# Attention scores from two float32r parts of queries and keys, in one 50-row matmul each

### What is the reference?

```python
heads = lambda w_: (h @ w_.T).reshape(B, T, HEADS, HD).transpose(0, 2, 1, 3)
q = _rms(heads(wq), qn_w)
k = _rms(heads(wk), kn_w)
v = heads(wv)
scores = jnp.einsum('bhqd,bhkd->bhqk', q, k) * HD ** (-0.5)
causal = jnp.tril(jnp.ones((T, T), bool))
scores = jnp.where(causal[None, None], scores, -jnp.inf)
attn = jax.nn.softmax(scores, axis=-1)
ao = jnp.einsum('bhqk,bhkd->bhqd', attn, v).transpose(0, 2, 1, 3).reshape(B, T, C) @ wo.T
```

### Which lines change?

Queries and keys are cut into two float32r parts in place of three bfloat16 ones, so VectorE leaves out one subtraction and one cast for each. The products are hi\*hi, hi\*lo and lo\*hi: 48 rows, with the two rows of the maximum 50, which fit one half of the array. A score is one matmul instead of a 64-row and a 34-row one that accumulate. The maxima's matmul has 48 float32r rows in place of 64 bfloat16 ones; the mask added to it stays bfloat16. The row of ones is made from row 32 on, so the third part of k is loaded behind it, and its waits are counted anew. The parts take 4 bytes an element in DRAM and on chip, and there are 2 stored and 3 loaded copies in place of 3 and 6.

```diff
-        part = {n: sb(n + "_part", [128, 3, HALVES, COLS], BF16) for n in "qk"}
+        part = {n: sb(n + "_part", [128, 2, HALVES, COLS], F32R) for n in "qk"}
...
                     ve.tensor_copy(hi, raw[n][:, :, :]).then_inc(front_step.sem, front_step.up())
                     dve.wait_ge(front_step.sem, front_step.at(t))
-                    ve.tensor_tensor(raw[n][:, :, :], raw[n][:, :, :], hi, ALU.subtract
-                                     ).then_inc(front_step.sem, front_step.up())
-                    dve.wait_ge(front_step.sem, front_step.at(t))
                     yield 13 + 3 * i
-                    ve.tensor_copy(mid, raw[n][:, :, :]).then_inc(front_step.sem, front_step.up())
-                    dve.wait_ge(front_step.sem, front_step.at(t))
-                    ve.tensor_tensor(lo, raw[n][:, :, :], mid, ALU.subtract).then_inc(s_cut.sem, 1)
+                    ve.tensor_tensor(lo, raw[n][:, :, :], hi, ALU.subtract).then_inc(s_cut.sem, 1)
...
-PARTS_Q, PARTS_K = (0, 0, 1, 1, 0, 2), (0, 1, 0, 1, 2, 0)
-MAIN = 4
-REST = 2 * AD + 2
+PARTS_Q, PARTS_K = (0, 0, 1), (0, 1, 0)
+PRODUCT_ROWS = len(PARTS_Q) * AD
+SCORE_ROWS = PRODUCT_ROWS + 2
...
                     for r, k in enumerate(parts):
                         src = io[n + "_dram"][k, b, u * 64:u * 64 + 64, tok].rearrange("(i y d) t -> y d i t", y=2, d=AD)
+                        if n == "k" and r == 2 and it < B:
+                            sp.wait_ge(s_kones, ones_made(it, c))
...
-                        rows = rows_of(h0, 64)
+                        rows, products = rows_of(h0, 64), rows_of(h0, PRODUCT_ROWS)
                         for i in range(heads):
                             last = mm(out[:, width * i:width * i + width],
-                                      qa[b][rows, 0, qc, h0 // 2 + i, 128 * (qt % 4):128 * (qt % 4) + 128],
-                                      ka[b][rows, 0, h0 // 2 + i, 512 * kc:512 * kc + width], start=True, stop=kc != qc,
-                                      tile_position=(rows.start, 0), skip_group_check=True)
+                                      qa[b][products, qc, h0 // 2 + i, 128 * (qt % 4):128 * (qt % 4) + 128],
+                                      ka[b][products, h0 // 2 + i, 512 * kc:512 * kc + width], start=True, stop=kc != qc,
+                                      tile_position=(products.start, 0), skip_group_check=True)
...
-                for part, n in enumerate((64, REST)):
-                    for y in range(2):
-                        rows = rows_of(y, n)
-                        last = mm(sc[x][:, y, off:512], ka[b][rows, part, x, 128 * j:128 * j + 128],
-                                  qa[b][rows, part, qc, x, off:512], start=part == 0, stop=part == 1,
-                                  tile_position=(rows.start, 0), skip_group_check=True)
+                for y in range(2):
+                    rows = rows_of(y, SCORE_ROWS)
+                    last = mm(sc[x][:, y, off:512], ka[b][rows, x, 128 * j:128 * j + 128],
+                              qa[b][rows, qc, x, off:512], start=True, stop=True,
+                              tile_position=(rows.start, 0), skip_group_check=True)
```

More of the change, by code:

```diff
@@ L209, in recurrent_phase @@
         s_w = sig("weights", 1, 16 * NWT)
-        s_x, s_parts = sig("x_in", 1, 32), sig("parts_stored", 1, 16 * 24)
+        s_x, s_parts = sig("x_in", 1, 32), sig("parts_stored", 1, 16 * 16)
         s_var, s_std, s_xn, s_mix = sig("var", 1), sig("std", 1), sig("xn", 1), sig("mixed", 6)
@@ L226, in recurrent_phase @@
         s_store = sig("s_stored", 1, 32)
-        front_step, back_step, tail_step = sig("dve_front_step", 15), sig("dve_back_step", 5), sig("dve_tail_step", 2)
+        front_step, back_step, tail_step = sig("dve_front_step", 11), sig("dve_back_step", 5), sig("dve_tail_step", 2)
         s_base = sig("transposed_base", 2)
@@ L253, in store_parts @@
                     sp.sem_inc(s_passed, 1)
-                    for k in range(3):
+                    for k in range(2):
                         for h in range(HALVES):
@@ L257, in store_parts @@
                                 sp.dma_start(io[n + "_dram"][k, b, 128 * h:128 * h + 128, bass.ds((t + 1) * TT, TT)],
-                                             part[n][:, k, h, TT * b:TT * b + TT]).then_inc(s_parts.sem, 16)
+                                             part[n][:, k, h, TT * b:TT * b + TT].bitcast(FP32)).then_inc(s_parts.sem, 16)
             def store_s(t):
@@ L824, in front @@
                 for i, n in enumerate("qk"):
-                    hi, mid, lo = (part[n][:, k, :, :] for k in range(3))
+                    hi, lo = (part[n][:, k, :, :] for k in range(2))
                     dve.wait_ge(s_rqk.sem, s_rqk.at(t, i + 1))
@@ L1053, in attention_phase @@
         arena = keep["arena"]
-        qa = [arena[:, 0:4 * T].rearrange("p (n c h t) -> p n c h t", n=2, c=QC, h=2), sb("qa1", [128, 2, QC, 2, 512], BF16)]
-        ka = [arena[:, 4 * T:8 * T].rearrange("p (n h t) -> p n h t", n=2, h=2), sb("ka1", [128, 2, 2, T], BF16)]
+        qa = [arena[:, 0:4 * T].bitcast(F32R).rearrange("p (c h t) -> p c h t", c=QC, h=2), sb("qa1", [128, QC, 2, 512], F32R)]
+        ka = [arena[:, 4 * T:8 * T].bitcast(F32R).rearrange("p (h t) -> p h t", h=2), sb("ka1", [128, 2, T], F32R)]
         v_st = [sb(f"v_st{b}", [128, KTS, 4, 32]) for b in range(B)]
@@ L1063, in attention_phase @@
         m = sb("m", [128, QC, 16])
-        mrow = sb("mrow", [16, QC, 2, 128], BF16)
+        mrow = sb("mrow", [16, QC, 2, 128], F32R)
         ps = keep["ps"]
@@ L1081, in attention_phase @@
         last_unit = {e[1:3]: k for k, e in enumerate(entries) if e[0] == "U"}
-        s_load = [[sig(f"loaded{b}{c}", 1, 16 * 24).sem for c in range(QC)] for b in range(B)]
+        s_load = [[sig(f"loaded{b}{c}", 1, 16 * 12).sem for c in range(QC)] for b in range(B)]
         s_mload = [[sig(f"m_loaded{b}{c}", 1, 16 * 4).sem for c in range(QC)] for b in range(B)]
@@ L1098, in attention_phase, with ones_made @@
         block = ctx.enter_context(nc.Block())
+        def ones_made(it, c):
+            return 8 if it else (2, 4, 6, 6)[c]
         @block.sync
@@ L1107, in load @@
                     sp.wait_ge(s_pv, (it - B) * NS + FIRST_STEP[3] + 4 * c + 4)
-                for to, n, parts in ((ka[b][:, :, :, tok], "k", PARTS_K), (qa[b][:, :, c, :, :], "q", PARTS_Q)):
+                for to, n, parts in ((qa[b][:, c, :, :], "q", PARTS_Q), (ka[b][:, :, tok], "k", PARTS_K)):
                     for r, k in enumerate(parts):
                         src = io[n + "_dram"][k, b, u * 64:u * 64 + 64, tok].rearrange("(i y d) t -> y d i t", y=2, d=AD)
+                        if n == "k" and r == 2 and it < B:
+                            sp.wait_ge(s_kones, ones_made(it, c))
                         for y in range(1 if it == 0 and c < 2 else 2):
-                            at_row = 64 * y + AD * (r % MAIN)
-                            sp.dma_start(to[at_row:at_row + AD, r // MAIN, :, :], src[y]).then_inc(s_load[b][c], 16)
+                            at_row = 64 * y + AD * r
+                            sp.dma_start(to[at_row:at_row + AD, :, :].bitcast(FP32), src[y]).then_inc(s_load[b][c], 16)
             def load_rows(it, c):
@@ L1120, in load_rows @@
                     for y in range(2):
-                        at_row = 64 * y + 2 * AD + k
-                        sp.dma_start(qa[b][at_row:at_row + 1, 1, c, :, :].rearrange("o h (q t) -> o (h q) t", t=128),
-                                     mrow[8 * y:8 * y + 8, c, k, :]).then_inc(s_mload[b][c], 16)
+                        at_row = 64 * y + PRODUCT_ROWS + k
+                        sp.dma_start(qa[b][at_row:at_row + 1, c, :, :].bitcast(FP32).rearrange("o h (q t) -> o (h q) t", t=128),
+                                     mrow[8 * y:8 * y + 8, c, k, :].bitcast(FP32)).then_inc(s_mload[b][c], 16)
             def store(it, c):
@@ L1171, in ones @@
                 for y in range(2):
-                    at_row = 64 * y + 2 * AD
-                    nc.gpsimd.memset(ka[b][at_row:at_row + 2, 1, :, tok], 1.0).then_inc(s_kones, 1)
+                    nc.gpsimd.memset(ka[b][64 * y + 32:64 * y + SCORE_ROWS, :, tok].bitcast(FP32), 1.0).then_inc(s_kones, 1)
             ones(0, slice(0, 512))
             pool.wait_ge(s_kones, 2)
+            ones(0, slice(512, 1024))
+            pool.wait_ge(s_kones, 4)
             for b in range(B):
@@ L1181, in _ @@
             pool.wait_ge(s_vst[0], 1)
-            ones(0, slice(512, T))
-            pool.wait_ge(s_kones, 4)
+            ones(0, slice(1024, T))
+            pool.wait_ge(s_kones, 6)
             values(1)
@@ L1186, in _ @@
             ones(1, slice(0, T))
-            pool.wait_ge(s_kones, 6)
+            pool.wait_ge(s_kones, 8)
             pool.wait_ge(s_one, 1)
@@ L1236, in maxima @@
                         if (qt, h0) == (4 * qc, 0) and kc == 0:
-                            pe.wait_ge(s_load[b][qc], 384 * (u + 1))
```

(23 more changed lines are left out.)

### Where does the old version spend its time?

One profiled execution on the slowest core, in us unless ns is written; L12 is line 12 of the kernel. 1 busy time (PEld: TensorE's weight loads), 2 busy tenths in 40 slices (PEclk: granted clock), 3 DMA queues, 4 the chain that ended last, 5 costly groups with the idle time before them and its releaser, 6 DMA issues. The chain is left out here.

```text
span 2620.9 us, 70945 instructions
## 1 busy us (share of the span) xinstructions
PE 2411.6 (92%) x28128; PEld 1743.3 (67%) x28128; DVE 1925.4 (73%) x3789; ACT 1276.5 (49%) x1940; POOL 189.2 (7%) x362
## 2 busy tenths in 40 slices
PE   5989889999888887699999999999999999999999
PEld 4777777777777776233333334333369999999999
DVE  6877777777777775598888888898746565656565
ACT  3333333333333331146676666676764545455454
POOL 0000000000000000302011011111350000000000
PEclk9999999999999999599999999999999999999999
DMA  2000011000000000212111121120220101010100
GB/s 79 14 23 22 23 26 27 23 22 22 22 23 22 23 18 19 54 44 78 33 51 45 34 55 37 35 62 6 70 77 26 38 22 40 21 40 20 40 22 27
DMA packets 144248, 90.48 MB, mean 35 GB/s; under 512 B 74688, under 2 KB 136768, under 8 KB 143872
## 3 DMA queue, kind: packets, MB, share of 16 engines
q1 hardware_dynamic: 141008, 79.92, 11.1%
q0 software_dynamic: 1840, 6.03, 0.7%
q10 hardware_dynamic: 1152, 0.79, 0.1%
HBM read 57.02 MB, written 29.36 MB: 33 GB/s over the span
## 5 line engine op out<-in xcount | busy, mean ns | idle before, releaser
L1412 DVE TENSOR_REDUCE a_mx<-ps 128x1 f32<-128x512 f32 (+3 forms) x1152 | 688.8, 655 | 111.5 <-PE ps L1245 56.4
L1388 ACT ACTIVATE a_pt<-ps 128x1024 f32<-128x1024 f32 (+3 forms) x640 | 540.0, 896 | 314.5 <-PE ps L1263 313.8
L1284 PE MATMUL ps<-a_pt,a_v_st 128*32 128x512 f32 (+3 forms) x2560 | 304.0, 547 | 1.1 <-POOL a_pt L1198 1.0
L1980 DVE TENSOR_TENSOR e_h_lo<-v_all,e_h_hi 128x512 fp32r<-128x512 f32 x208 | 151.0, 727 | 157.4 <-ACT e_h_hi L1830 154.5
L1263 PE MATMUL ps<-arena 64*128 64x512 bf16 (+7 forms) x1280 | 197.4, 353 | 19.6 <-ACT a_pt L1388 9.7
L1240 PE MATMUL ps<-arena 64*128 64x512 bf16 (+3 forms) x640 | 196.8, 364 | 18.8 <-DMA arena<-q_scratch 11.6
L1263 PE MATMUL ps<-a_qa,a_ka 64*128 64x512 bf16 (+7 forms) x1280 | 188.7, 352 | 15.2 <-ACT a_pt L1388 9.7
L1240 PE MATMUL ps<-a_ka,a_qa 64*128 64x512 bf16 (+3 forms) x640 | 186.9, 352 | 2.4 <-DVE a_mx L1412 1.1
L1828 ACT ACTIVATE v_all<-ps 128x512 f32<-128x512 f32 x176 | 104.4, 593 | 128.1 <-PE ps L1716 124.9
L1240 PEld LDWEIGHTS ps<-arena 64*128 64x128 bf16 x640 | 58.4, 96 | 161.1 <-DVE a_mx L1412 129.2
L1240 PEld LDWEIGHTS ps<-a_ka,a_qa 64*128 64x128 bf16 x640 | 57.7, 95 | 145.0 <-DVE a_mx L1412 124.7
(11 more groups left out here) (338 smaller groups left out, 5668.6 us busy)
## 6 DMA issues: line engine op xcount, KB each, us to landing
v_all<-o_scratch SPq DMA_DIRECT2D x256, 32.0 KB
o_scratch<-a_o_sb SPq DMA_DIRECT2D x31, 256.0 KB, 2.5
q_scratch<-r_q_part SPq DMA_DIRECT2D x192, 32.0 KB, 1.5
k_scratch<-r_k_part SPq DMA_DIRECT2D x192, 32.0 KB, 1.5
a_ka<-k_scratch SPq DMA_DIRECT2D x192, 32.0 KB, 1.8
a_qa<-q_scratch SPq DMA_DIRECT2D x192, 32.0 KB, 1.8
arena<-k_scratch SPq DMA_DIRECT2D x180, 32.0 KB, 1.9
arena<-q_scratch SPq DMA_DIRECT2D x180, 32.0 KB, 1.8
```

Of the source, the lines that this page charges most:

```text
L1284: last = mm(po[32 * h:32 * h + 32, off:512], v_st[b][:, j, h, :], pt[h // 2][g % 2][:, h % 2, off:512], start=(j == 0), stop=(j == 4 * qc ...
L1388: nc.scalar.activation(pt[x][g % 2][:, :, off:512], sc[x][:, :, off:512], ACT.Exp).then_inc(s_p[x], 1)
L1412: ve.tensor_reduce(mx[:, place_of(h0):place_of(h0) + heads, qt, kc], pm[:, k % RING, 0:heads * width].rearrange("p (h w) -> p h w", h=head ...
L1980: ve.tensor_tensor(lo[dst][:, o:o + 2, :], tmp[m % 2][:, :, :], hi[dst][:, o:o + 2, :], ALU.subtract).then_inc(s_lo.sem, s_lo.up())
```

### How long did it take before?

| | |
|---|---|
| time, median of 3 runs | 2629.74 us (2621.84 to 2636.45) |
| span of the profiled execution | 2620.9 us |
| PE busy | 2411.6 us (92%) |
| DVE busy | 1925.4 us (73%) |
| ACT busy | 1276.5 us (49%) |
| mean granted TensorE clock | 0.978 |

### Did it help?

Run time went up by 3.9%.

| | before | after |
|---|---|---|
| time, median of 4 runs each | 2633.09 us | 2736.1 us |
| ratio | | 1.0391 (95% interval 1.0354 to 1.0427) |
| span of the profiled execution (its time) | 2620.9 us | 2727.7 us (2729.43 us) |
| PE busy | 2411.6 us | 2526.3 us |
| DVE busy | 1925.4 us | 1894.2 us |

The kernel became 3.9% slower. The first exponential of the attention, which ends the recurrent stage and its handover, started at 1084 us before and at 1091 us after. The steps up to the start of the last exponential took 843 us before and 942 us after, and what follows 694 and 695 us. So nearly all of the loss lies in the attention's steps.

A forecast was written before the change was run, and what follows sets the result against it. The prediction took TensorE and VectorE as both nearly full in the attention, with VectorE becoming the bound; 2630 - 85 (attention) - 12 (recurrent stage) gave about 2533 us. It predicted 2535 us, 8 in 10 between 2485 and 2605.

The forecast's parts named there:

- The claim that TensorE and VectorE bound the attention: Attention stage: both engines run nearly full, TensorE 190.68 and VectorE 171.73 us of a 200 us stretch.
- TensorE, without the second score matmul, would be busy for some 80% of the stage: Attention stage: TensorE would drop from 95% to some 80% busy, and VectorE becomes the bound.
- VectorE's idle share, 28 us of 200, could largely come back: Attention stage: at most about 125 us over some 900 us could come back; two thirds, 85 us, counted.
- The claim that float32r isn't dearer by the column: Attention matmuls: float32r costs about the same as bfloat16, 281 against 272 ns for 256 columns.
- the sum: Whole kernel: 2630 - 85 (attention) - 12 (recurrent stage) gives about 2533 us.
- The way to the other side: Attention: float32r matmuls in the two 64-row halves don't overlap, kernel takes about 2720 us; slower given 0.10.
- The 12 us from VectorE's dropped operations in the recurrent stage: Recurrent stage: VectorE loses 36 us of subtractions and casts; a third, 12 us, counted as TensorE is busier.

### Why was the prediction wrong?

**The main cause.** The kernel is 103 us slower because the matmuls of the row maxima became float32r. With these matmuls alone turned back to bfloat16 (the upper halves of the same words), and scores, stored parts and their transfers left in float32r, the kernel took 2638.7 us in place of 2736.1. The rest of the change nearly cancels: with bfloat16 everywhere, two parts and one matmul a score it took 2606.8 us, so taking the second score matmul and the third part away is worth 23 us against 2630 before, and turning all but the maxima to float32r costs 32 us. The steps of this ladder are -23, +32 and +97 us (they add up to 106 and not 103 us, as the kernel before took 2633 us beside the change and 2630 us beside these runs).

**How the maxima cost it.** In part by a longer loop. A regular step has 512 queries and four full maxima, which VectorE reduces from three banks; the last maximum of a step waits for a bank, and in TensorE's order the sums and the next step's first maximum come behind it. A float32r weight load lasts 183 ns where nothing disturbs it, a bfloat16 one 93 ns. Where it stands directly before its matmul, the matmul is about 0.1 us later, and that happens twice in the loop. The regular step grew from 2.49 us, four gapless reductions of 0.62 us, to 2.70 us, with VectorE idle 0.22 us in each. Over the 245 steps that ran at 2.4 GHz in both kernels that is 29 us. With bfloat16 maxima the step is 2.51 us. With half the columns reduced it is 2.44 us, shorter by what one reduction saves, so VectorE is in the loop. That it is the load and not another property of float32r is read from the starts and durations in the trace; no run changed the load alone.

In larger part by the clock. Of the attention's steps 235 us ran at 1.2 GHz, against 40 us before. Most of that, 162 us, lies in the first seven steps of the iterations, which begin with four diagonal, ever narrower ones; behind the first iteration, which begins at 1.2 GHz in both kernels, none lost the clock there before, and six of seven did after. In the fifth iteration TensorE did 154 matmuls there in 14.8 us before, at a granted clock of 1.00, and 128 in 22.3 us after, at 0.56. The 62 steps that lost the clock cost 70 us more than before. With the score matmuls issued twice in all diagonal steps and the first two of each group of queries, 69 us at 1.2 GHz were left and the kernel was 44 us faster, for all the added work. With bfloat16 maxima 95 us were left, and with bfloat16 everywhere 76 us. So the missing matmul without float32r maxima doesn't bring the clock down that far, nor does float32r with more score matmuls in those steps; the two together do. Why they do stays open; with the doubled matmuls, too, the fifth iteration lost the clock at its head.

**The claim that TensorE and VectorE bound the attention** was right. Two steps drawn from it were not. One is that TensorE, without the second score matmul, would be busy for some 80% of the stage: with bfloat16 everywhere it was 752 of 822 us, 91%, and 51 us less than before, though the removed matmuls' rows show 109.5 us busy for one batch alone; most of their busy time must have lain over that of other matmuls. The other is that VectorE's idle share, 28 us of 200, could largely come back when TensorE gets less to do, 85 us in all. In the regular steps VectorE had no idle time; its idle share came from other steps. With bfloat16, where nothing else is dearer, the removed matmul brought 23 us instead of 85. An average over the stage hid two kinds of steps.

**The claim that float32r isn't dearer by the column, and so that the matmuls that stay keep their cost,** is the step that failed with the sign: it put the weight loads at nothing. It rested on the expert stage, at 123 ns for a matmul of 256 columns. The expert stage's row shows the weight loads busy for 361 of 370 us, and the trace of the kernel before had their price, 189 ns in the mean against 95 ns for bfloat16:

```profile
L1716 PEld LDWEIGHTS ps<-e_h_hi,arena 128*128 128x128 f32 x96 | 15.0, 189 | 0.0
```

The stream itself is hardly dearer: a 512-column float32r matmul whose weights had been loaded ahead lasts 387 to 399 ns, a bfloat16 one 376 to 387 ns.

**The clock** was not in the sum at all, which leaves it at the 0.98 to 1.00 of before; it fell to 0.88 in the attention, and the steps that lost it cost 70 us.

**The way to the other side** was that float32r matmuls in the two 64-row halves don't overlap, at 2720 us. The time is close by chance, as the mechanism isn't there: two float32r score matmuls of 512 columns, one in each half, take 0.40 us together in the timeline of after, no longer than one alone (387 to 399 ns). The Trainium skill, "TensorEngine Tiling (Array Packing)", section "Key Properties", says that different tiles can run weight loads and matmuls in parallel; for these float32r matmuls the trace agrees.

**The 12 us from VectorE's dropped operations in the recurrent stage** didn't come. VectorE's busy time fell there from 511 to 486 us of a 660 us stretch, but TensorE stayed at 592 and 594 us, and the attention's first exponential came 7 us later than before, not earlier. What the loads and the handover took of these 7 us stays open.

### What carries over to other kernels?

Look at a paced stretch step by step before a share of its idle time is counted as gain: four reductions in every step without a gap meant here that nothing taken from the other engine came back there (2.49 us with and without the second score matmul). When a type changes, price the weight load beside the columns, and look where the load stands directly before its matmul in a loop between two engines. When TensorE's work shrinks but the steps don't shrink with it, look at the granted clock around the thinnest steps, and keep the two changes, less work and slower operands, apart in a run each.

### What did the runs show of the hardware that was not expected?

At the head of the fifth iteration TensorE's granted clock fell to 1.2 GHz after 2.50 us with 0.89 us of idle time (before the change it held through 0.76 us), and stayed there for nearly 20 us in which the profile has it busy throughout (19.70 of 19.83 us). More matmuls, each issued again over its own result, made the kernel 44 us faster.

A float32r weight load of 128 columns lasts about twice a bfloat16 one (183 against 93 ns with 48 or 50 rows; with 128 rows 189 ns in the mean). Reading every second bfloat16 element out of float32r words, as weights and as moving data, left the load at 96 ns.
